# Two layers of graph, attention and experts on one core: routing norms ahead of the weight loads, an earlier fold of the projection weights, moments in two batches, fewer fillers

## The chip, the cores and the metric

One core of a Trainium2 chip runs the whole program. The metric is the time of one execution on the device in microseconds (us), as the median of several runs. Times inside the program are counted from the start of the profiled span.

## The reference

x is 3125 rows of 256 float32 values; there are 50000 edges (src, dst, weight). Two layers follow each other, and each adds two things to x.

```
xn = layernorm(x)
# layer 0, graph: quaternion linear map, then a weighted sum over edges,
support = [C @ A_h, D @ A_h + C @ B_h];  out[src] += support[dst] * weight
gnn0 = tanh(batchnorm(out))
# layer 0, mixer: linear attention, 8 heads of 32, then an MLP
q, k, v = split(xn @ Wqkv.T);  q, k = elu(.) + 1
t = q @ (k.T v) / (q . sum(k));  x1 = ln1(t + xn)
mix0 = ln2(gelu(x1 @ W1.T + b1) @ W2.T + b2 + x1)
x = x + gnn0 + mix0
# layer 0, experts: the best 2 of 8, softmax over the two scores
x = x + sum_e combine_e * (relu(xn' @ W1_e + b1_e) @ W2_e + b2_e)
# layer 1: graph attention over the first edges, and linear attention with
#          k and v normalised per head (4 heads of 64), wo, bo
# layer 1, experts: h = gelu(xn @ W1 + b1), the best 1 of 8 by h @ Wg, p_e * (h @ Wd_e + bd_e)
```

Everything is float32. Layer 1 projects the normalised rows with wk, wv and the graph's weight g_w. Since k and v are normalised per head of 64 columns, the kernel takes each head's mean out of the columns of wk and wv once ("folding"), and it multiplies g_w by the two attention vectors once, so that the projection gives the attention scores as eight more columns.

## The kernel before

Rows stand in T = 25 tiles of 128. The program is a chain of phases, each an `nc.Block` with one instruction list for each engine; between two blocks all engines meet, and a block ends when its last engine ends. Engines inside a block wait for each other by semaphores.

*graph0* (L365 to L1140). The 50000 edges are cut into 488 blocks of 128 (`EBLK`). For each block POOL gathers 128 rows of `support` (L540, an indirect DMA), ACT weighs the one-hot matrix (L582), PE multiplies (L1036) and DVE adds to the accumulator (L762). Beside this stream the mixer runs tile by tile. `plan()` (L294 to L362) writes the order out by hand: `put(stage, i, slot)` puts a stage of the mixer behind a block of the stream, and `pace(KV, t)`, `pace(QUERY, t)`, `pace(MLP, t)` give the slots of tile t; each engine walks the same plan and executes what is its own. MLP tiles stand at slot 340 + 4t, so the last one is at 436. The stages that matter here: `shift` (L905) adds the second norm's bias to x, five tiles at a time; `moments` (L776) turns row statistics into mean and variance with seven small operations, `moments_root` takes the square root on ACT, `moments_end` (L787) ends it; `last` (L912, L916) writes the second norm of two tiles into x; `spin` puts filler matmuls into the stream. Three sets of moments exist in the stream and the tail (k = 1 at the queries, k = 2 at slot 449, and the last behind the stream). After the stream, in the tail, PE runs `SPIN_TAIL` fillers (L1007), ACT takes tanh in parts (L659), and PE transposes tile after tile (L1127) and multiplies with the gate (L1130).

*rt0*, `phase_route0` (L1147). DVE takes the top two of eight scores, counts rows per expert (`sort_vector` L176, with two small matmuls of `sort_tensor` L266, L267), and places rows into 56 blocks of 128 rows (`FBLK0`) by one-hot matmuls (`invert_vector` L214, `invert_tensor` L253). ACT issues the eight loads of the second expert weights w2 (L1193, 1 MB each), then normalises 25 tiles (L1189), which SP stores (L1179); then it issues the bias loads. The first two norms stand ahead of one Exp (L1197), the rest behind it. PE ends with 36 fillers.

*ex0*, `phase_experts` (L1273). For each of 56 blocks POOL fetches the rows (L1258) and sends results; PE flips them (L1373), 32 matmuls give the hidden layer (L1248, ReLU on ACT L1324), 16 give the result (L1388). DVE turns the flipped rows (L1337), picks the block's first weights (L1344, L1345) and adds the bias (L1351). The order on DVE is turn and pick of block j + 2, then the result of block j. PE begins with 10 fillers. `pe.wait_ge(s_w2)` stands ahead of the second block's hidden matmuls.

*cp1*, `phase_combine_project` (L1519). SP loads wk, wv, g_w and the attention vectors (L1549, L1551), then the experts' rows y by groups (L1556). DVE folds (L1645 to L1653), then adds the experts' rows (L1661), takes statistics and moments (L1680), and per head variances (L1687) of the projected tiles. ACT normalises (L1603), PE transposes (L1744), projects (L1751, L1757) and sums key times value (L1763). PE begins with 46 fillers and waits for the fold (`s_fold`) before its first projection.

*ar1*, `phase_attend_route` (L1800), is attention, the first linear map of layer 1's experts and their routing; it uses the same sort helpers. *ex1*, `phase_experts1` (L1408), runs 32 blocks, with 12 fillers ahead of the first flip (L1471).

Fillers of all phases but graph0 come from `spin` (L258): a matmul of a zero tile into a bank that nobody reads. A float32 matmul is two passes on PE and two records in the trace, so 46 fillers are 92 records. `SPIN_SORT` = (14, 16) gives the fillers of `sort_tensor` and of `invert_tensor`, the latter for 25 columns.

## Time and profile before

| quantity | value |
|---|---|
| median of 3 runs | 1775.69 us (1774.57 to 1777.87) |
| profiled execution | 1782.45 us, its span 1780.70 us |
| PE busy | 1608.9 us, 90% |
| DVE, ACT, POOL busy | 1031.0, 815.5, 742.9 us |
| graph0 stream ends, rt0 starts | about 770 us, 819.2 us |
| ex0, cp1, ex1 start | 865.4, 1295.0, 1624.5 us |
| mean granted clock of PE | 0.958 of full speed |

### The profile page before, as it was taken

Reading aid. Unit: us, or ns where it says so; the run is one execution under the profiler, and the core shown is the slowest. Engines: PE = TensorE matmul, PEld = TensorE weight load, DVE = VectorE, ACT = ScalarE, POOL = GpSimd, SP = SyncE. Lnnn points to the kernel's source line nnn. Section 1 sums busy time; section 2 is a strip of 40 time slices with the busy share of each in tenths; the row PEclk is TensorE's granted clock in tenths of the full one; section 3 lists DMA queues with packets and bytes.
Section 4 is the critical chain, followed back from the end, with each engine's and each line's share of the span. In section 5 each row is a group of like instructions: output and inputs, shape, how many; then the busy total and the mean of one; then the engine's idle time right before and its main releaser. Section 6 shows DMA issues by size and latency. Waiting matters only on the chain. (4 is left out here: it accounts for less than half of the span.)

```text
span 1780.7 us, 29938 instructions
## 1 busy us (share of the span) xinstructions
PE 1608.9 (90%) x9271; PEld 1381.2 (78%) x9272; DVE 1031.0 (58%) x2279; ACT 815.5 (46%) x2466; POOL 742.9 (42%) x853
## 2 busy tenths in 40 slices
PE   3869889977888998998999999999789979998997
PEld 3847567755776777997899999999666669997886
DVE  6888886689888556857232223333168676624332
ACT  3329668845777775441322223322124446661110
POOL 1377766656767777710133333333200172001442
PEclk9969999988999999997999999999899989999999
DMA  5134623352336733426311111111077333233552
GB/s 157 49 100 107 104 86 90 89 81 78 100 91 189 198 107 98 93 24 199 110 32 35 34 34 35 35 35 35 14 216 182 108 70 123 104 120 136 178 173 91
DMA packets 98896, 175.49 MB, mean 99 GB/s; under 512 B 26166, under 2 KB 68101, under 8 KB 98529
## 3 DMA queue, kind: packets, MB, share of 16 engines
q0 software_dynamic: 36944, 105.34, 23.1%
q1 hardware_dynamic: 51994, 58.07, 10.1%
q10 hardware_dynamic: 9846, 10.70, 1.9%
q8 instruction: 57, 0.93, 0.2%
q14 instruction: 55, 0.44, 0.1%
HBM read 137.95 MB, written 38.03 MB: 99 GB/s over the span
## 5 line engine op out<-in xcount | busy, mean ns | idle before, releaser
L540 POOL DMA_INDIRECT g_rows<-support,g_idx x488 | 473.7, 971 | 212.1 <-issue 131.6
L1036 PE MATMUL banks<-g_rows,g_hot 128*128 128x256 f32 x976 | 293.2, 407 | 68.9 <-DVE g_acc L762 40.0
L1036 PEld LDWEIGHTS banks<-g_rows,g_hot 128*128 128x128 f32 x976 | 176.8, 199 | 133.4 <-issue 87.9
L762 DVE TENSOR_TENSOR g_acc<-g_acc,banks 128x256 f32 x488 | 204.2, 419 | 121.1 <-PE banks L1036 67.1
L1324 ACT ACTIVATE ex_hs<-banks,ex_b 128x128 f32<-128x128 f32 x448 | 121.6, 383 | 294.8 <-PE banks L1248 294.8
L1248 PEld LDWEIGHTS banks<-ex_xt,ex_w 128*128 128x128 f32 x1792 | 208.7, 192 | 4.5 <-issue 0.9
L1248 PE MATMUL banks<-ex_xt,ex_w 128*128 128x128 f32 x1792 | 209.3, 275 | 1.2 <-DVE ex_xt L1337 1.2
L1388 PE MATMUL banks<-ffn_w,ex_hs 128*128 x896 | 202.5, 379 | 0.0
L582 ACT ACTIVATE g_hot<-g_hot,g_recw 128x128 f32<-128x128 f32 x488 | 167.0, 392 | 76.6 <-DVE g_hot L756 76.6
L1388 PEld LDWEIGHTS banks<-ffn_w,ex_hs 128*128 128x128 f32 x896 | 166.0, 190 | 20.3
L988 PE MATMUL banks<-ffn_w 128*128 128x272 f32 (+1 forms) x640 | 176.9, 400 | 0.8 <-ACT ffn_w L593 0.8
L988 PEld LDWEIGHTS banks<-ffn_w 128*128 128x128 f32 x640 | 120.6, 194 | 32.3 <-ACT ffn_w L593 15.0
L1337 DVE COPY ex_xt<-banks 128x256 f32<-128x256 f32 x56 | 23.8, 424 | 183.7 <-PE banks L1373 183.7
L591 ACT ACTIVATE ffn_w<-ffn_w 128x136 f32<-128x136 f32 (+1 forms) x320 | 109.8, 391 | 34.6 <-DVE ffn_w L733 34.5
L1424 POOL DMA_INDIRECT ex_hin<-hidden,token x32 | 30.7, 960 | 205.0 <-SPq L1414 142.4
L1485 PE MATMUL banks<-f_wd,ex_hs 128*128 x512 | 115.7, 379 | 0.0
L593 ACT ACTIVATE ffn_w<-ffn_w 128x136 f32<-128x136 f32 (+1 forms) x320 | 109.5, 390 | 0.0
L1485 PEld LDWEIGHTS banks<-f_wd,ex_hs 128*128 128x128 f32 x512 | 94.9, 190 | 11.7
L260 PE MATMUL banks<-zeros 128*128 128x256 f32 x374 | 88.9, 400 | 7.3 <-PEq L386 4.5
L1248 PE MATMUL banks<-ar_xt,f_w 128*128 128x128 f32 x800 | 94.6, 277 | 0.0
L1248 PEld LDWEIGHTS banks<-ar_xt,f_w 128*128 128x128 f32 x800 | 92.6, 194 | 0.0
L260 PEld LDWEIGHTS banks<-zeros 128*128 128x128 f32 x374 | 75.3, 203 | 19.2 <-issue 7.9
(405 smaller groups left out, 2611.5 us busy)
## 6 DMA issues: line engine op xcount, KB each, us to landing
hidden<-ar_ht SPq DMA_DIRECT2D x25, 512.0 KB, 2.9
ffn_w<-in_f_w SPq DMA_DIRECT2D x8, 1024.0 KB
ffn_w<-in_f_w ACTq DMA_DIRECT2D x8, 1024.0 KB, 12.0
f_wd<-in_f_wd SPq DMA_DIRECT2D x8, 1024.0 KB, 7.8
g_rows<-support,g_idx POOLq DMA_INDIRECT x488, 2.8
cp_y<-results SPq DMA_DIRECT2D x10, 512.0 KB, 7.6
graph<-cp_gr SPq DMA_DIRECT2D x25, 130.0 KB, 2.9
support<-g_td SPq DMA_DIRECT2D x25, 128.0 KB, 1.7
```

The source lines that it names most:

```text
L260: pe.matmul(half, m.zeros[:, 0:P], m.zeros[:, :], start=fresh, stop=fresh)
L540: pool.indirect_dma_start(out=rows[j % RING][:, :], out_offset=None, in_=d.support, in_offset=bass.IndirectOffsetOnAxis(ap=idx[:, j:j + 1] ...
L582: act.activation(h, h, ACT.Identity, scale=recw[:, j:j + 1]).then_inc(s_hot, 1)
L591: act.activation(p[:, u, 0, :], p[:, u, 1, :], ACT.Identity, scale=packed[:, i * PB + u:i * PB + u + 1])
L593: ins = act.activation(p[:, u, 1, :], p[:, u, 1, :], ACT.Identity, scale=wcol[:, i * PB + u:i * PB + u + 1])
L762: dve.tensor_tensor(a, a, out_bank[j % 6].unsqueeze(1), ALU.add).then_inc(s_add, 1)
L988: ins = pe.matmul(perm[:, 0:2 * nb], lane_of(i)[:, u, :], flat_pay_of(i)[:, u * 2 * nb:(u + 1) * 2 * nb], start=c == GCOL0[g], stop=c == G ...
L1036: pe.matmul(out_bank[j % 6], hot[j // EB % 3][:, j % EB, :], rows[j % RING][:, :], start=True, stop=True).then_inc(s_sum, 1)
L1248: ins = pe.matmul(hp[q // 4][:, q % 4 * P:q % 4 * P + P], w1[:, h, q * P:q * P + P], xt[:, h, :], start=h == 0, stop=h == CH - 1)
L1324: ins = act.activation(hs[s][:, q, :], hp[s][q // 4][:, q % 4 * P:q % 4 * P + P], function, bias=b1[s][:, q:q + 1])
L1388: ins = pe.matmul(yp[s][:, 0:C], hs[s][:, q, :], w2[:, bass.ds(e, 1), q, :], start=q == 0, stop=q == HC - 1)
L1485: ins = pe.matmul(yp[j % 2][:, 0:C], hs[j % 2][:, q, :], m.wd[:, bass.ds(e, 1), q, :], start=q == 0, stop=q == HC - 1)
```

## The change

- graph0: the moments of the second norm are taken in two batches, tiles 0 to 15 at slot 414 and tiles 16 to 24 at slot 449. `last` of tiles 0 to 15 moves to slots 417 to 445, the rest stays at 451 to 455. The five `shift` move from slots 416 to 432 to slots 334 to 350. The tail's fillers go from 24 to 17. The tile of Wqkv becomes a tile shared by the program, `m.kvg`.
- The fillers of the sort helpers go from (14, 16) to (6, 8).
- rt0: ACT issues the bias loads first, then norms 0 to 7, Exp, norms 8 to 24, and then four w2 loads; the other four w2 loads are issued by SP behind the row stores. Eight slots for normalised rows instead of six. 14 end fillers instead of 36.
- ex0: SP loads wk, wv, g_w and the attention vectors at the start; DVE folds them after the result of block 1, in smaller linked steps. 6 fillers instead of 10.
- cp1: no weight loads, no fold and no wait for it; 12 fillers instead of 46.
- ar1: 4 fillers instead of 7; some tiles share memory. ex1: 8 fillers instead of 12.

```diff
-SPIN_TAIL = 24
-SPIN_SORT = (14, 16)
+SPIN_TAIL = 17
+SPIN_SORT = (6, 8)
...
     for k in range(5):
-        put("shift", k, pace(MLP, T - 1) - 20 + 4 * k)
-    for i in range(0, T, 2):
-        put("last", i, min(pace(MLP, T - 1) + 15 + i // 2, EBLK))
+        put("shift", k, pace(QUERY, T - 1) + 14 + 4 * k)
+    half = NORMED0[1]
+    for i in range(0, half, 2):
+        put("last", i, pace(MLP, half - 1) + 17 + 2 * i)
+    for i in range(half, T, 2):
+        put("last", i, pace(MLP, T - 1) + 15 + (i - half) // 2)
...
-    for k, slot in ((1, pace(QUERY, T - 1) + 10), (2, pace(MLP, T - 1) + 13)):
+    for k, slot in ((1, pace(QUERY, T - 1) + 10), (2, pace(MLP, half - 1) + 14), (3, pace(MLP, T - 1) + 13)):
...
                     elif stage == "last":
                         both = range(i, min(i + 2, T))
-                        if i == 0:
-                            dve.wait_ge(s_mix2, T)
+                        dve.wait_ge(s_mix2, max(both) + 1)
...
-                        if i == 2:
-                            dve.wait_ge(s_st2, T)
-                        moments()
+                        if i > 1:
+                            dve.wait_ge(s_st2, NORMED0[i - 1])
+                            dve.wait_ge(s_raw, NORMED0[i - 1])
+                        moments(part_of(i))
```

rt0, on SP and ACT:

```diff
                 sp.dma_start(d.normed0[t * P:(t + 1) * P, :], xs[t % NORMED][:, :]).then_inc(s_kept[t % NORMED], 16)
+            for e in range(X // 2):
+                sp.dma_start(w2[:, e, :, :], d.f0_w2[e, :, :].rearrange("(h p) o -> p h o", p=P)).then_inc(m.s_w2, 16)
...
-            for e in range(X):
-                act.dma_start(w2[:, e, :, :], d.f0_w2[e, :, :].rearrange("(h p) o -> p h o", p=P)).then_inc(m.s_w2, 16)
-            for t in range(2):
+            act.dma_start(m.b1_all[:, :, :], d.f0_b1).then_inc(s_bias, 16)
+            act.dma_start(m.b2[:, :, :].rearrange("p e c -> p (e c)"), ...
+            for t in range(8):
                 norm(t)
             act.wait_ge(s_diff, 1)
             act.activation(m.prob[:, :, 1], top[:, :, 1], ACT.Exp).then_inc(s_exp, 1)
-            for t in range(2, T):
+            for t in range(8, T):
                 norm(t)
...
+            for e in range(X // 2, X):
+                act.dma_start(w2[:, e, :, :], d.f0_w2[e, :, :].rearrange("(h p) o -> p h o", p=P)).then_inc(m.s_w2, 16)
...
-            spin(pe, m, m.psum[4][:, 0:C], 36)
+            spin(pe, m, m.psum[4][:, 0:C], 14)
```

ex0, on DVE; the code taken out of cp1 did the same with each of the two 512-column products in one operation:

```diff
+            def fold():
+                link = Chain(dve, s_folding)
+                dve.wait_ge(s_kvg, 16 * 5)
+                heads = lambda i: m.kvg[:, :, i * C:i * C + C].rearrange("p k (h c) -> p k h c", h=H1)
+                for i in range(2):
+                    ins = dve.tensor_reduce(centre[:, :, i * H1:(i + 1) * H1], heads(i), AX.X, ALU.add)
+                link(ins)
+                link(dve.tensor_scalar(centre[:, :, :], centre[:, :, :], 1.0 / D1, None, ALU.mult))
+                for i in range(2):
+                    dve.tensor_tensor(heads(i), heads(i), centre[:, :, i * H1:(i + 1) * H1].unsqueeze(3).to_broadcast([P, CH, H1, D1]), ALU.subtract)
+                for u in range(2):
+                    for h in range(CH):
+                        link(dve.tensor_tensor(scaled[:, :], m.kvg[:, h, 2 * C:3 * C], attn[:, u, :], ALU.mult))
+                        link(dve.tensor_reduce(m.kvg[:, h, 3 * C + (1 - u) * H1:3 * C + (2 - u) * H1],
+                                               scaled[:, :].rearrange("p (h c) -> p h c", h=H1), AX.X, ALU.add))
...
                 result(j, s, k)
+                if isinstance(j, int) and j == 1:
+                    fold()
```

`link` makes the next DVE instruction wait until the linked one has ended.

## Rows read from the trace of the kernel before

**Rows 1.** The page's costliest groups: busy us, mean ns, idle before.

```profile
L260 PE MATMUL banks<-zeros 128*128 128x256 f32 x374 | 88.9, 400 | 7.3 <-PEq L386 4.5
```

**Rows 2.** Table by stretches: PE, PEld, DVE, ACT, POOL busy, clock, DMA share, GB/s.

```profile
712.80:770.00 57.20, 57.18 (x344) 51.71 (x345) 41.00 (x102) 21.56 (x63) 37.71 (x38) 1.00 0.52 90
788.80:792.60 3.80, 3.80 (x38) 3.79 (x37) 3.17 (x10) 3.80 (x5) 0.00 (x0) 1.00 0.00 0
792.60:814.20 21.60, 21.60 (x113) 21.60 (x112) 14.21 (x39) 1.67 (x3) 0.00 (x0) 0.50 0.00 1
...
1295.00:1317.70 22.70, 22.14 (x96) 19.04 (x97) 13.49 (x40) 2.58 (x5) 0.37 (x2) 0.94 0.75 225
1318.00:1417.00 99.00, 93.06 (x442) 63.12 (x441) 75.55 (x233) 47.89 (x129) 0.00 (x0) 1.00 0.59 162
```

**Rows 3.** Gathers of POOL by group, 655:700, 712.8:746, 746:770; the additions of L905.

```profile
L540 POOL DMA_INDIRECT g_rows<-support,g_idx x34 | 35.5, 1044 | 10.4 <-issue 8.5 <-PE banks L1036 1.8
...
L540 POOL DMA_INDIRECT g_rows<-support,g_idx x26 | 26.8, 1031 | 7.9 <-issue 7.6 <-PE banks L1036 0.3
...
L540 POOL DMA_INDIRECT g_rows<-support,g_idx x13 | 12.3, 944 | 5.3 <-issue 3.0 <-PE banks L1036 2.3
...
L905 DVE TENSOR_TENSOR x<-x,g_lnrow x5: 1474/1474/1475, 669.5 to 693.5; 128x1280 f32<-128x1280 f32 x5
```

**Rows 4.** Timeline of the graph's tail: start us, duration us, engine, line, what.

```profile
784.71 4.26 PE L1007 MATMUL banks<-zeros 128*128 128x256 f32 x19
...
784.55 8.23 ACT L659 ACTIVATE g_mix<-g_mix,g_aff 128x640 f32<-128x640 f32 x10
```

**Rows 5.** Timeline of rt0, and the DMA rates of 819:866 in 40 slices.

```profile
838.43 1.09 ACT L1189 ACTIVATE rt_xs<-x,nmr,rstd 128x256 f32<-128x256 f32 x2 [21.84 <-issue]
...
839.06 18.46 SPq L1179 DMA_DIRECT2D normed<-rt_xs  x25
...
827.94 0.16 DVE L192 SCALAR_TENSOR_TENSOR rt_small<-rt_small,banks 128x8 f32<-128x8 f32 x1 [1.97 <-PE banks L267]
...
848.07 17.05 PE L260 MATMUL banks<-zeros 128*128 128x256 f32 x72
...
GB/s 15 172 317 371 371 376 348 350 348 346 351 347 347 349 350 348 349 349 348 349 357 382 382 381 187 220 107 123 226 267 279 249 239 131 290 307 334 58 0 0
```

**Rows 6.** Timeline of ex0's start and fourth block; the gathers' landing (DMA issues, 865.4:872).

```profile
866.38 0.98 POOL L1258 DMA_INDIRECT ex_xin<-normed,ex_token  x1 [0.79 <-POOL ex_token L1255]
...
ex_xin<-normed,ex_token POOLq DMA_INDIRECT x2, 2.8
...
870.26 0.38 PE L1373 MATMUL banks<-ident,ex_xin 128*128 128x128 f32 x2
...
894.59 0.42 DVE L1337 COPY ex_xt<-banks 128x256 f32<-128x256 f32 x1 [3.37 <-PE banks L1373]
...
895.66 1.23 DVE L1345 COPY ex_w<-ffn_w 128x2048 f32 x1
...
894.28 3.62 PE L1388 MATMUL banks<-ffn_w,ex_hs 128*128 x16
```

**Rows 7.** Timeline of cp1's start.

```profile
1302.60 1.28 DVE L1645 TENSOR_REDUCE cp_centre<-cp_w 128x8 f32<-128x512 f32 x2 [7.46 <-DMA cp_attn<-in_g_ar]
...
1307.73 1.00 DVE L1661 SCALAR_TENSOR_TENSOR x<-cp_y,prob,x 128x256 f32<-128x256 f32 x2
...
1318.19 0.18 DVE L1680 RECIPROCAL rstd<-scratch 128x3 f32<-128x3 f32 x1 [1.27 <-ACT scratch L1597]
...
1322.59 0.67 DVE L1687 TENSOR_REDUCE cp_headvar<-cp_square 128x8 f32<-128x512 f32 x1
...
1296.03 20.91 PE L260 MATMUL banks<-zeros 128*128 128x256 f32 x92
```

**Rows 8.** Timeline of ar1's and ex1's starts.

```profile
1423.22 0.87 DVE L1972 SCALAR_TENSOR_TENSOR ar_r<-ar_r,ar_cols,banks 128x256 f32<-128x256 f32 x2 [2.73 <-DMA ar_bo<-in_bo]
...
1624.51 7.59 PE L260 MATMUL banks<-zeros 128*128 128x256 f32 x24 [2.13 <-PEq L1814]
```

More of the change, by code:

```diff
@@ L459, in phase_graph0, with part_of @@
         first_pay = [flat[:, s * FPAY:(s + 1) * FPAY] for s in range(4)]
+        def part_of(k):
+            return slice(0, T) if k < 2 else slice(NORMED0[k - 2], NORMED0[k - 1])
         def lane_of(i):
@@ L549, in _, with root @@
             act.dma_start(m.x[0:LAST, T - 1, :], d.x[(T - 1) * P:N, :]).then_inc(s_x[5], 16)
-            def root(k):
+            def root(k, q=slice(0, T)):
                 act.wait_ge(s_var, k + 1)
-                act.activation(m.scratch[:, 3, :], m.scratch[:, 2, :], ACT.Sqrt).then_inc(s_std, 1)
+                act.activation(m.scratch[:, 3, q], m.scratch[:, 2, q], ACT.Sqrt).then_inc(s_std, 1)
             def norm(a, t, out, sem):
@@ L617, in _ @@
                     elif stage == "moments_root":
-                        root(i)
+                        root(i, part_of(i))
                     elif stage == "mlp_norm":
@@ L661, in _ @@
             act.activation(aff[:, 3, :], aff[:, 2, :], ACT.Sqrt)
-            root(3)
+            root(4)
         @block.vector
@@ L774, in build_support, with moments @@
                 ins.then_inc(s_built, 1)
-            def moments():
-                dif, dev, var = (m.scratch[:, i, :] for i in range(3))
-                even, odd = m.stats[:, :, 0:3], m.stats[:, :, 3:6]
+            def moments(q=slice(0, T)):
+                dif, dev, var = (m.scratch[:, i, q] for i in range(3))
+                even, odd = m.stats[:, q, 0:3], m.stats[:, q, 3:6]
                 dve.tensor_tensor(dif, even[:, :, 1], odd[:, :, 1], ALU.subtract)
                 dve.tensor_tensor(dev, even[:, :, 2], odd[:, :, 2], ALU.add)
-                link(dve.tensor_tensor(m.mean[:, :], even[:, :, 1], odd[:, :, 1], ALU.add))
-                dve.tensor_scalar(m.mean[:, :], m.mean[:, :], 0.5, None, ALU.mult)
+                link(dve.tensor_tensor(m.mean[:, q], even[:, :, 1], odd[:, :, 1], ALU.add))
+                dve.tensor_scalar(m.mean[:, q], m.mean[:, q], 0.5, None, ALU.mult)
                 dve.scalar_tensor_tensor(out=var, in0=dif, scalar=0.25, in1=dif, op0=ALU.mult, op1=ALU.mult)
@@ L785, in moments, with moments_end @@
                 dve.tensor_tensor(var, var, dev, ALU.add).then_inc(s_var, 1)
[L787 removed]
+            def moments_end(k, q=slice(0, T)):
                 dve.wait_ge(s_std, k + 1)
[L789 to L790 removed]
+                link(dve.reciprocal(m.rstd[:, q], m.scratch[:, 3, q]))
+                dve.scalar_tensor_tensor(out=nmr[:, q], in0=m.mean[:, q], scalar=-1.0, in1=m.rstd[:, q],
                                          op0=ALU.mult, op1=ALU.mult).then_inc(s_mom, 1)
@@ L907, in _ @@
                         both = range(i, min(i + 2, T))
-                        if i == 0:
-                            dve.wait_ge(s_mix2, T)
+                        dve.wait_ge(s_mix2, max(both) + 1)
                         for t in both:
                             past(dve, s_x2, t - 1)
-                            dve.scalar_tensor_tensor(out=ta[t % 2][:, :], in0=mix[:, t, :], scalar=m.mean[:, t:t + 1], in1=lnrow[:, 0, :],
+                            dve.scalar_tensor_tensor(out=flat2(tb[t % 2])[:, 0:C], in0=mix[:, t, :], scalar=m.mean[:, t:t + 1], in1=lnrow[:, 0, :],
                                                      op0=ALU.subtract, op1=ALU.mult).then_inc(s_scaled, 1)
@@ L1291, in phase_experts, with _ @@
             w1, b1 = [m.f1_w1] * SLOTS, [m.f1_b1] * SLOTS
+        attn = sb("attn", [P, 2, C])
+        scaled = sb("scaled", [P, C])
+        centre = sb("centre", [P, CH, G])
         flip, yp, hp = m.psum[0:2], m.psum[2:4], [m.psum[4:6], m.psum[6:8]]
+        @block.sync
+        def _(sp):
+            for i, a in enumerate((d.wk, d.wv, d.g_w)):
+                sp.dma_start(m.kvg[:, :, i * C:i * C + C], a.rearrange("(h p) o -> p h o", p=P)).then_inc(s_kvg, 16)
+            for u, a in enumerate((d.g_al, d.g_ar)):
+                sp.dma_start(attn[:, u, :], a.rearrange("h c -> (h c)").rearrange("(a c) -> a c", a=1).to_broadcast([P, C])).then_inc(s_kvg, 16)
         @block.gpsimd
@@ L1519, in phase_combine_project @@
 def phase_combine_project(nc, m, d):
-    s_w, s_chain, s_fold, s_comb, s_stats, s_var, s_std, s_moments = m.sems("cp1", "w chain fold comb stats var std moments")
+    s_chain, s_comb, s_stats, s_var, s_std, s_moments = m.sems("cp1", "chain comb stats var std moments")
     s_normed, s_flipped, s_turned, s_kv, s_gr, s_square, s_held, s_headvar, s_headstd, s_heads, s_sum = m.sems(
```

65 lines of the change are left out of this document (21 added, 44 removed).

## The prediction

> **What bounds the kernel now.** I read the page first: the PE is busy nine tenths of the span, but 374 of its records are L260, matmuls of zeros that only fill time, 88.9 us of them [rows 1]. The share of PE therefore says little. Where fillers stand on the path, the next question is which other engine or transfer is late at the same place. The chain of waits on the page is empty for this kernel, so I went to the table by stretches [rows 2] and then to the timelines of each engine at the six places that the diff touches [rows 3 to 8]. The reader is to see three kinds of place. In the graph phase the gather stream of POOL sets the pace up to block 448 and the PE after it: from 712.8 to 770 us PE has 57.18 of 57.20 us of work [rows 2]. At three phase starts and ends a run of fillers ends last: 72 passes that end routing at 865.12, 92 passes up to 1316.94 in the combine phase, 24 up to 1632.1 before the last experts [rows 5, 7, 8]. And in the blocks of the first experts PE is full and DVE has slack.
>
> The profiled execution is 1782.45 us, 1.75 more than its span of 1780.70. The median of the timed runs, 1775.69, lies 6.76 us (0.38%) under it. I make the sum on the profiled execution and take its difference off the median.
>
> **Graph phase, stream.** Three edits move DVE work. (a) Five additions of L905, 1.474 us each, leave slots 416 to 432, where POOL is the bound. There a gather issue takes 1.044 us in the mean instead of 0.944: 34 x 0.100 = 3.4 us lost, nearly all of it beside these five [rows 3]. They go to slots 334 to 350, where I read the stream as waiting for an unpacking step anyway. Taken at nothing there: -3.4; if that cover is missing it comes back whole. (b) Eight of thirteen pairs of `last` go from slots after 451 to slots 417 to 445. Their price on POOL is read where they stand now: 26 x (1.031 - 0.944) = 2.3 us for 13 pairs, 0.17 a pair [rows 3]. Eight pairs put 1.4 us on the POOL-bound stretch. What they leave behind is a PE-bound stretch with its own fillers [rows 2], so nothing comes back there. (c) One more set of moments: seven small operations and two more on DVE, a square root with a table load out and back on ACT. A table load is 1.28 us wherever one shows; two of them stand in front of the edge weighing of ACT. With the small operations of some 0.2 us each I bound this by 0 (POOL runs blocks ahead) and 4.1 (all of it in series), and take 1.9, near the middle, since no row here shows which engine is late. Sum: -3.4 + 1.4 + 1.9 = -0.1, taken as 0; bounds -2 and +5.
>
> Here a page bears on (a): the Trainium skill, "SBUF — State Buffer", section "Who interferes with whom", tells of a probe in which a two-input tensor operation did not stall a DMA issued by GpSimd. By that the move would give nothing, and the stream would come to +3.3. The row disagrees: the gathers' mean is 10% longer in the stretch of the five additions, so I go by the row.
>
> **Tail of the graph phase.** SPIN_TAIL 24 to 17 takes 14 passes off. Nineteen took 4.26 us [rows 4], 0.224 each: 3.1 us. The flips wait for tanh parts of ACT, of which ten take 8.23 us from 784.55 [rows 4], so the second is done at 786.2. PE then starts at 786.3 rather than 788.8: **-2.5**. Bounds: -1 if flips catch up with tanh (0.82 us a part against 0.62 us a tile), -4 if the higher clock lasts longer into the loop.
>
> **Routing.** Now ACT issues eight 1 MB loads before its first normalisation, which starts at 838.43 after 21.84 us of issuing; 25 row stores follow and take 18.46 us from 839.06 [rows 5]. After, norms start near 820.5. 25 x 0.55 us + 1.3 for the table load end at 835.5, with stores at the same pace. Then w2: 8.4 MB at the 349 GB/s of the plateau [rows 5] is 24.0 us, landed by 860. Neither ends the phase. Its end is the fillers: PE starts them at 848.07 and needs 17.05 us for 72 [rows 5]. After: the wait of DVE on the count matmuls (1.97 us, behind 28 filler passes) [rows 5] is about halved with 12 passes, so all comes 1.0 us sooner, 847.1. At 0.224 a pass 72 passes are 16.1, so about 1.0 was lost to the low clock at their start; 28 passes take 6.3 + 1.0 and some 0.2 more for the lower activity ahead: 7.5. End 854.6 against 865.12: -10.5. Bounds -12 (end of DVE's table, 851) and -8.6 (issue of w2 on two queues as slow as now).
>
> **Start of the experts.** Now the gather is issued at 866.38 and lands 2.8 us later; fillers cover it and the first flip is at 870.26, 4.85 after the start at 865.41 [rows 6]. After, fillers end 3.1 us into the phase and the flip waits for the gather, which shares the queues with the last megabytes of w2 and 1 MB of projection weights. Between 3.8 us (no contention) and 6.2 (behind all of w2); I take 6.0, since the DMA engines are full: +1.1. PE idles 3 us ahead of it; I add 1.0 for a low clock in its first matmuls, bounds 0 and 3.8 (one block's 32 passes twice as long). **-8.4** for both phases together.
>
> **The fold beside the experts.** Its present form runs from 1302.60 to 1307.73, 5.1 us [rows 7]. The new one does the last four wide operations as eight halves of about 0.40, each waiting for the one before: 2.5 + 0.2 + 2.5 + 1.6 less overlaps, about 6.2 us, after the second block's result. DVE's slack is its idle of 3.37 us ahead of the turn, and 0.6 us from the end of the weight copy (895.66 + 1.23 = 896.9) to the end of the PE's L1388 (897.5 by its issue times) [rows 6]: 4.0. So PE stalls 6.2 - 4.0 = 2.2, once, and I add 0.4 for the clock: **+2.6**. Bounds +1 and +4. The five loads are issued on SP, which has nothing else at that time.
>
> **Combine phase.** Now DVE waits 7.46 us for the attention weights, folds, and first combines at 1307.73 [rows 7]. After, y's first group is at the head of SP's queue; the same queue delivered its first half megabyte by 1298.2, so DVE begins at 1298.4: 9.3 sooner. A wait of 1.27 us for ACT goes too [rows 7], as ACT was then busy with PE's late flips. DVE reaches the first head sums 10.6 sooner (1322.59 before) [rows 7]. The 92 fillers end at 1316.94; 24 passes end at 1302 and are not last. PE then idles about 1.5 us, and 4 us more before the first products; 0.8 for the clock: **-9.8**, bounds -11 and -8.
>
> **Last phases.** The 7 fillers ahead of L2174 stand beside a 2.73 us wait of DVE for the bias [rows 8]: 0. The sort's fewer fillers are matched by DVE; +0.2 for the clock. Before the last experts 24 passes take 7.59 us [rows 8] and hide five gathers; with 16 of them the first gather (landed about 1629.2) is last: **-1.5**, bounds 0 and -2.
>
> Sum: 0 - 2.5 - 8.4 + 2.6 - 9.8 + 0.2 - 1.5 = -19.4. Profiled: 1763.0. Median: 1756.3.
>
> **Rivals.** *The clock falls in the gaps.* After the pause ahead of the combine phase the granted clock is 0.94 in the mean, in the tail loop 0.50 for 21.6 us [rows 2]. Fewer fillers leave PE idle at the start of the experts, ahead of the first products and ahead of the last experts. If each starts at 1.2 GHz, two blocks' hidden matmuls (3.8 us each) double, about +3.8 above what I took, and 1.5 each in the other two places: +6.8, so 1763.1. The Trainium skill, "TensorE: Matmul & The Clock Gate", section "Why this matters for your kernels", warns of just such idle gaps between bursts. For it: the tail. Against: most of the new gaps are short beside the pauses that lowered the clock here.
>
> *The graph stream takes the new work in series.* ACT's table loads and the pairs add up and the additions of L905 lose cover: +5, so 1761.3. For it: POOL-bound slots. Against: the sum already holds half of the moments' price, and L905 leaves for slots ahead of the bound.
>
> *Loads are late, so routing's gain stays small.* If row stores keep the present pace of 18.46 us, w2 starts at 843 and is in at 867; the second block's matmuls wait for it: routing and start together give 4 instead of 8.4, so 1760.7.
>
> *Slower: the projection runs at the low clock.* The tail loop shows it: PE full and yet 0.50 for all of it, 0.191 us a record (21.60/113) against 0.100 (3.80/38) at full clock [rows 2]. If the clock falls in the two idle gaps ahead of the first products and the light mix of the projection does not win it back, each of 25 tiles costs 3.3 us more (3.7 us now). It passes the gain after 6 tiles; all 25 would be +82, 1839. Against: the same mix, PE busy 94%, is granted 1.00 for all of 1318 to 1417 [rows 2]. Here the skill's same page, section "Part 4: PE-mode transpose", says that transposes don't count as busy; the tail loop, mostly transposes, agrees, and the projection has few.
>
> **How the numbers follow.** Forecast 0.53, clock 0.21, stream 0.12, late loads 0.08, projection slow 0.03, something unseen 0.03 (shared out). The likeliest is 1756.3, by itself 1750 to 1762. The rivals on the same side lie at 1761 to 1763, and the clock with one other at 1768; all low bounds at once give about 1745, all high ones about 1771, and neither is likely. Range 1747.5 to 1767. A measurement tells 0.2%, 3.6 us, from nothing. Faster needs less than 1772.1: 0.94 of the cases. Within 0.2%: 0.02, a part of the projection case and of the unseen. Slower: 0.04.
>
> **What would show it.** Right: first norm of routing near 820.5, w2's issues after the last norm, the last fillers ending about 35 us into the phase rather than 46; one stall of 2 to 3 us of PE in the blocks of the experts, about 25 to 32 us in; the first combine about 3.5 us after its phase's start; first products 10 us sooner in their phase; tail flips 2.5 us sooner after the last tanh part. Wrong: PE at 0.5 in the first blocks or in the projection; POOL's mean gather above 1.04 in slots 414 to 448, or a longer span up to the tail; DMA releasing the second block. If the graph stream gives more than 3 us either way, or a stretch at half clock lasts over ten, the forecast fails.

## The result and the profile after

| | before | changed |
|---|---|---|
| median | 1781.32 us (17 runs, 1774.57 to 1787.95) | 1772.19 us (17 runs, 1763.18 to 1776.69) |
| profiled execution | 1782.45 us | 1763.18 us |
| its span | 1780.7 us | 1761.5 us |
| mean granted clock | 0.958 | 0.956 |

The ratio is 0.9945, with a 95% interval of 0.9928 to 0.9961: the change makes the kernel 9.8 us faster (7 to 13), or 9.1 by the medians. Forecast were 19.4, and a time of 1756.3. The time lies 15.9 us above the forecast, from two sources. The three runs of before that the forecast was hung on (median 1775.69) were among its faster ones: over 17 runs the median is 5.6 us higher. And the gain is 10.3 us smaller than forecast.

The two profiled executions differ by 19.3 us, which looks like the forecast to a tenth. It isn't. The table takes both traces apart between the same instructions, with a second trace of each kernel beside them (from the experiments below). All values are us, each the difference of two starts on the timeline (the second row counts from the end of the last addition).

| stretch | before | before, 2nd | changed | changed, 2nd | forecast |
|---|---|---|---|---|---|
| stream, block 100 to 487 | 537.1 | 537.2 | 537.7 | 537.3 | 0 |
| last block to first flip of the tail | 15.9 | 15.9 | 13.6 | 13.6 | -2.5 |
| tail: 25 tiles | 24.9 | 21.6 | 15.0 | 20.1 | 0 |
| routing, start to the next phase | 46.2 | 46.2 | 34.5 | 35.8 | -10.5 |
| experts, start to second flip | 9.4 | 9.4 | 15.4 | 14.5 | +2.1 |
| fifth flip to sixth (the fold) | 7.25 | 7.24 | 11.58 | 11.55 | +2.6 |
| combine, start to first products | 29.7 | 29.8 | 19.6 | 19.8 | -9.8 |
| first products to last | 92.4 | 91.7 | 94.8 | 95.7 | 0 |
| last experts, first gather to end | 155.6 | 156.2 | 155.8 | 155.2 | -1.5 |

The tail of the graph phase took 9.9 us less in the profiled execution of the changed kernel, and nothing in the change explains that. It differs from execution to execution, by where in the loop the granted clock falls; I call it the lottery of the clock below. What decides where it falls is not shown by any run here.

The table by stretches for the tail of the changed kernel (columns as in [rows 2]):

```profile
788.20:804.20 16.00, 15.58 (x150) 15.52 (x150) 15.31 (x47) 7.90 (x10) 0.00 (x0) 1.00 0.00 1
```

and for the tail of its second trace, which `after_again` left:

```profile
786.50:795.70 9.20, 9.20 (x90) 9.20 (x91) 8.58 (x26) 7.82 (x10) 0.00 (x0) 1.00 0.00 0
795.70:808.00 12.30, 11.95 (x62) 11.85 (x61) 8.84 (x25) 0.00 (x0) 0.00 (x0) 0.50 0.00 1
```

The same 150 records take 16 us at a granted clock of 1.00. Where the clock falls in the middle, the loop goes on at half speed, as in [rows 2] of before, where it fell after 3.8 us. Without the tail's tiles the two profiled executions differ by 9.3 us, and the two second traces (spans 1777.7 and 1765.8) by 11.9 - 1.5 = 10.4. That agrees with the 9.1 to 9.8 us of the timed runs.

**Routing** went as forecast. ACT's first norm and SP's stores, in the timeline of the changed kernel:

```profile
810.36 4.04 ACT L1198 ACTIVATE rt_xs<-x,nmr,rstd 128x256 f32<-128x256 f32 x8 [3.53 <-PEq L390]
...
810.99 16.64 SPq L1186 DMA_DIRECT2D normed<-rt_xs  x25
827.67 13.78 SPq L1188 DMA_DIRECT2D ffn_w<-in_f_w  x4
```

The phase starts at 809.5, so the first norm stands 0.9 us into it, against 19.2 in [rows 5]. The fillers at the end:

```profile
836.51 7.18 PE L260 MATMUL banks<-zeros 128*128 128x256 f32 x28
844.44 2.83 PE L260 MATMUL banks<-zeros 128*128 128x256 f32 x12 [0.75 <-PEq L1161]
851.80 0.54 PE L1411 MATMUL banks<-ident,ex_xin 128*128 128x128 f32 x2 [4.53 <-DMA ex_xin<-normed,ex_token]
852.86 6.67 PE L1257 MATMUL banks<-ex_xt,ex_w 128*128 128x128 f32 x32 [0.52 <-DVE ex_xt L1357]
```

28 passes take 7.18 us (forecast 7.5). The last two rows are the first miss: PE waits 4.53 us for the first gather, and then the 32 passes of the first hidden layer take 6.67 us, at half clock (0.55 from 852.86 to 859.5). The kernel before does them in 3.84:

```profile
871.16 3.84 PE L1248 MATMUL banks<-ex_xt,ex_w 128*128 128x128 f32 x32 [0.52 <-DVE ex_xt L1337]
```

The gather was issued 1 us into the phase and its landing took over 5 us. The DMA issues and rates of 844 to 852 in the changed kernel show beside what:

```profile
DMA packets 2689, 2.79 MB, mean 349 GB/s; under 512 B 64, under 2 KB 2656, under 8 KB 2688
...
kvg<-in_wk SPq DMA_DIRECT2D x1, 256.0 KB, 10.8
...
ex_xin<-normed,ex_token POOLq DMA_INDIRECT x2, 6.4
```

and the rates of 842 to 860 in 40 slices when the engines come free, near 857:

```profile
GB/s 348 346 353 339 360 335 357 341 355 348 344 355 339 360 353 360 339 353 391 310 348 339 357 387 307 346 348 355 337 362 296 184 184 9 0 0 0 0 0 0
```

**The fold** makes one stall, as forecast, but a longer one. Timeline of DVE and PE, changed kernel:

```profile
875.67 1.27 DVE L1382 TENSOR_REDUCE ex_centre<-kvg 128x8 f32<-128x512 f32 x2
...
881.70 0.42 DVE L1390 TENSOR_REDUCE kvg<-ex_scaled 128x4 f32<-128x256 f32 x1
882.46 0.42 DVE L1357 COPY ex_xt<-banks 128x256 f32<-128x256 f32 x1 [0.34 <-DVE kvg L1390]
...
884.89 5.44 PE L1257 MATMUL banks<-ex_xt,ex_w 128*128 128x128 f32 x32 [2.47 <-DVE ex_w L1365]
```

From 875.67 to 882.12 the fold holds DVE for 6.45 us (6.2 in the forecast). PE waits 2.47 (2.2 in the forecast) and then works 5.44 us on what takes 3.73 elsewhere: the clock after the gap costs 1.7 where 0.4 was taken.

**Combine.** Its first combine stands 3.5 us into the phase, as forecast (12.7 in [rows 7]), and the first products come 10.1 us sooner. But the products then take 2.4 to 3.3 us longer than in the first trace of before. DVE, ACT, PE and SP of the changed kernel:

```profile
1287.46 1.01 DVE L1677 SCALAR_TENSOR_TENSOR x<-cp_y,prob,x 128x256 f32<-128x256 f32 x2 [3.41 <-DMA cp_y<-results]
...
1312.32 0.39 ACT L1662 ACTIVATE cp_gr<-banks 128x264 f32<-128x264 f32 x1 [5.00 <-DMA logit_l<-cp_gr]
...
1314.18 0.71 PE L1779 MATMUL banks<-cp_kn,cp_vn 128*128 128x129 f32 x4 [2.94 <-DVE cp_vn L1715]
...
1298.64 0.60 SPq L1599 DMA_DIRECT2D project_col<-in_k_b  x1
1299.28 3.55 SPq L1587 DMA_DIRECT2D cp_y<-results  x4
...
1303.95 2.23 SPq L1607 DMA_DIRECT2D graph<-cp_gr  x1
```

ACT may write a tile of the graph table only when the store two tiles earlier has landed, and SP reaches the first of these stores at 1303.95, behind its other loads. In the kernel before it stood here:

```profile
1321.24 0.35 SPq L1576 DMA_DIRECT2D graph<-cp_gr  x1
```

That is 26.3 us into the phase, 3.5 us ahead of the first products; now it is 20.1 us in, 0.4 us behind them. The products got 10 us ahead, the stores 6. From the second products to the third it now takes 6.8 us, where before it took 3.7. A second stall, from the fifth to the sixth, stands in both kernels (5.8 us now, 7.2 before).

**Last experts.** 16 passes ran at the low clock and took 6.00 us; the second block's gather is then late:

```profile
1605.09 6.00 PE L260 MATMUL banks<-zeros 128*128 128x256 f32 x16 [2.21 <-PEq L1829]
1610.92 1.04 PE L1509 MATMUL banks<-ident,ex_hin 128*128 128x128 f32 x8
1613.77 0.41 PE L1509 MATMUL banks<-ident,ex_hin 128*128 128x128 f32 x2 [1.81 <-DMA ex_hin<-hidden,token]
```

The 1.6 us won at the first flip ([rows 8]: 24 passes, 7.59 us) are given back there.

### The profile page after: what moved, and what is told of

It reads as the page before. It is cut to its first block and busy times, and to the rows that moved or that the text cites. A ratio compares the mean times of both kernels' runs of the same rounds, so it can differ in the third digit from the quotient of the medians.

```text
span 1761.5 us, 29511 instructions
## 1 busy us (share of the span) xinstructions
PE 1566.3 (89%) x9043; PEld 1338.3 (76%) x9044; DVE 1030.8 (59%) x2292; ACT 817.0 (46%) x2469; POOL 742.8 (42%) x853
## 5 line engine op out<-in xcount | busy, mean ns | idle before, releaser
L1257 PEld LDWEIGHTS banks<-ex_xt,ex_w 128*128 128x128 f32 x1792 | 213.1, 196 | 7.3 <-issue 3.8
L1257 PE MATMUL banks<-ex_xt,ex_w 128*128 128x128 f32 x1792 | 213.8, 279 | 3.7 <-DVE ex_w L1365 2.5
L1426 PEld LDWEIGHTS banks<-ffn_w,ex_hs 128*128 128x128 f32 x896 | 166.2, 190 | 20.1
L995 PEld LDWEIGHTS banks<-ffn_w 128*128 128x128 f32 x640 | 120.6, 194 | 32.0 <-ACT ffn_w L600 14.8
L1273 POOL COPY ex_slot<-dest 128x1 int32 (+1 forms) x56 | 10.2, 182 | 189.2 <-DVE ex_ys L1371 189.2
L1481 ACT ACTIVATE ex_hs<-banks 128x512 f32<-128x512 f32 x32 | 19.1, 597 | 137.4 <-PE banks L1509 137.4
## 6 DMA issues: line engine op xcount, KB each, us to landing
ffn_w<-in_f_w ACTq DMA_DIRECT2D x4, 1024.0 KB, 12.6
```

The costliest lines, as they stand in the source:

```text
L995: ins = pe.matmul(perm[:, 0:2 * nb], lane_of(i)[:, u, :], flat_pay_of(i)[:, u * 2 * nb:(u + 1) * 2 * nb], start=c == GCOL0[g], stop=c == G ...
L1257: ins = pe.matmul(hp[q // 4][:, q % 4 * P:q % 4 * P + P], w1[:, h, q * P:q * P + P], xt[:, h, :], start=h == 0, stop=h == CH - 1)
L1426: ins = pe.matmul(yp[s][:, 0:C], hs[s][:, q, :], w2[:, bass.ds(e, 1), q, :], start=q == 0, stop=q == HC - 1)
```

## The experiments

**A second trace of each kernel.** `after_again` and `before_again`, without an edit.

> The changed kernel once more, for a second trace. Theory: the profiled execution of the changed kernel (span 1761.5) had luck in the tail of the graph phase: its 25 transpose tiles took 15.0 us there against 24.9 us in the kernel before, as the granted clock stayed at 1.00 for 16 us of the tail instead of 3.8. An ordinary execution then has a tail of 23 to 25 us and a span near 1770, and the ratio of the timed runs is 0.993 to 0.996. Rival: fewer fillers ahead of the tail keep the clock up, the tail takes about 15 us again, the span is near 1762 and the missing time of the timed runs is elsewhere.

Measured: median 1768.66 us (8 runs, 1760.14 to 1773.84), ratio 0.9932 (0.9906 to 0.9958). The profiled execution (span 1765.8) has a tail of 20.1 us, between theory and rival. The kernel before had a median of 1782.20 in the same session, that is, in runs taken beside these on the same chip (18 runs), so here the change gave 13.5 us and not 9.1: by the medians its size is known to some 4 us only.

> The kernel before once more, for a second trace of it. Theory: its tail has the same lottery as the changed kernel's (15 to 26 us for the 25 tiles, by where the clock falls), so this execution's tail may be anything between, and all other stretches repeat within 1.5 us (routing 46.2, the experts 412.5, combine 120 to 122). Rival: its tail is 25 us again, and the lottery belongs to the change.

Measured: 1779.60 us (12 runs, 1774.51 to 1783.22), ratio 1.0003 to the other runs of the same kernel in its session (median 1778.01). Its tail, in the table by stretches:

```profile
786.00:796.30 10.30, 10.30 (x88) 9.89 (x87) 6.83 (x21) 8.32 (x11) 0.00 (x0) 1.00 0.01 2
796.30:810.00 13.70, 13.70 (x72) 13.70 (x72) 9.39 (x26) 0.00 (x0) 0.00 (x0) 0.50 0.00 0
```

21.6 us. Over the traces with transposes in the tail (these and two more below) it took 24.9 and 21.6 us with the old number of fillers, 15.0, 20.1, 25.6 and 25.8 with the new one. The lottery belongs to both kernels. Every other stretch of before repeats within 0.9 us.

**The tail without the lottery.** `tail_matmul` is the changed kernel, `before_matmul` the kernel before, each with

```diff
-                    ins = pe.transpose(m.psum[4 + t % 4][:, h * P:h * P + P], turned[:, h, t * P:(t + 1) * P], m.ident[:, :])
+                    ins = pe.matmul(m.psum[4 + t % 4][:, h * P:h * P + P], turned[:, h, t * P:(t + 1) * P], m.ident[:, :], start=True, stop=True)
```

> The changed kernel with the 50 transposes of the graph's tail written as matmuls with the identity as moving operand. Theory: transposes leave the clock to fall, matmuls hold it at 1.00; a tile then takes about 0.75 us instead of 1.17 at the low clock, and the tail's 25 tiles 18 to 19 us in every execution, so the timed runs lose some 5 us and their spread shrinks. Rival: the clock falls all the same (the phase is too thin for it) and the tail takes 25 us or more.

> The kernel before with the tail's transposes written as matmuls, the pair to tail_matmul (1768.1). With the tail at 21.8 us in both, the difference of the two is the change without the tail's lottery. Theory: the lottery is alike in both kernels, so this one runs at 1778 to 1779 with a narrow spread, and the change is worth 10 us. Rival: the tail favours the changed kernel (its fillers end sooner), the kernel before has its 25 us in most executions, and this one comes to 1776 or less, so the change is worth 8 or less.

Measured: `tail_matmul` 1768.09 us (6 runs, 1766.84 to 1770.43), `before_matmul` 1777.26 (11 runs, 1775.96 to 1779.99). The tail of `tail_matmul`:

```profile
785.80:807.60 21.80, 21.80 (x195) 21.80 (x196) 17.65 (x47) 7.83 (x10) 0.00 (x0) 1.00 0.00 1
```

The clock stays at 1.00 for all 25 tiles, and the tail takes 21.8 us in both kernels, and in the three further traces with this edit below. The spread of the timed runs falls from 13.5 us to 3.6 and from 13.4 to 4.0 (with 6 and 11 runs for 17). The size was off: the two matmuls in float32 leave four records of a tile where the two transposes leave two, so a tile takes 0.89 us and not 0.75 (transposes: 0.62 at full clock, 1.17 at half). The change without its lottery is worth 1777.26 - 1768.09 = 9.2 us by the medians and 7.9 by the two traced spans (1774.1 and 1766.2). The two kernels were timed in different sessions, though, whose medians of the kernel before are 1776.7 and 1782.2, so this does not fix the size better than the other pairs do. The Trainium skill, "TensorE: Matmul & The Clock Gate", section "Part 4: PE-mode transpose", says that transposes don't count as busy for the clock. These rows agree: a loop that is fully busy in both forms kept the clock in five traces of five with matmuls, and in one of six with transposes.

**Half the transposes, and the old places in the stream.** `old_half` is the changed kernel with `shift`, `moments` and `last` where they were, and in the tail only h = 0 as a matmul.

```diff
-NORMED0 = (0, 16, T)
+NORMED0 = (0, T, T)
...
-        put("shift", k, pace(QUERY, T - 1) + 14 + 4 * k)
+        put("shift", k, pace(MLP, T - 1) - 20 + 4 * k)
...
+                    if h == 0:
+                        ins = pe.matmul(...)
+                    else:
                         ins = pe.transpose(...)
```

> The changed kernel with the old places of the moments, the last pairs and the shifts in the stream (one batch at slot 449), and in the tail one of the two transposes of a tile as a matmul. Stream: theory that the three moves cancel, from block 100 to block 487 it takes 537.1 us as before and 537.1 to 537.7 after; rival: the changed places cost 1 us or more and this one is shorter by that. Tail: theory that one matmul in two keeps the clock at 1.00, a tile takes 0.75 us and the tail 18.6; rival: half the transposes are enough to lose the clock and the tail takes 22 to 28.

Measured: 1764.32 us (6 runs, 1762.11 to 1767.12). Its tail:

```profile
786.00:805.80 19.80, 18.75 (x169) 18.66 (x168) 18.94 (x53) 6.99 (x9) 0.00 (x0) 1.00 0.00 1
```

19.0 us from first to last flip at a clock of 1.00: one matmul in two is enough. The stream takes 536.2 us with the old places. With the new ones it took 536.8 to 537.7 over nine traces, with the old ones in the kernel before and its variants 536.9 to 537.2 over four. The three moves cancel within a microsecond, but not as the forecast put it. Gathers of POOL by group in the changed kernel, 575:610 and 655:700:

```profile
L547 POOL DMA_INDIRECT g_rows<-support,g_idx x24 | 26.0, 1085 | 10.3 <-issue 5.5 <-PE banks L1043 4.8
...
L547 POOL DMA_INDIRECT g_rows<-support,g_idx x36 | 34.6, 962 | 11.0 <-issue 8.5 <-PE banks L1043 2.4
```

The slow gathers went with the additions (1044 ns to 962 where they left, 1085 where they are now), 24 x 0.14 = 3.4 us again. There was no cover: counted from block 100, POOL issues the gather of block 400 at 433.9 to 435.5 us in the five traces with the old places and at 437.1 to 438.1 in the nine with the new, 2.9 later in the mean. By block 432 the old places have paid the same (477.4 and 477.8 in the mean), and at the last block it is 550.3 and 550.5. So the additions cost their 3 us wherever they stand, and the moved pairs and the added set of moments together cost 0.2. The Trainium skill, "SBUF — State Buffer", section "Who interferes with whom", also says that an instruction of DVE with two inputs in SBUF contends with a GpSimd instruction that reads SBUF. That rule, and not the probe that I weighed in the forecast, is the one the rows agree with.

**One half of the change at a time.** `fewer_only` is `before_matmul` with every filler count of the change and nothing else of it; `moves_only` is `tail_matmul` with every filler count of before.

```diff
-SPIN_TAIL = 24
-SPIN_SORT = (14, 16)
+SPIN_TAIL = 17
+SPIN_SORT = (6, 8)
...
-            spin(pe, m, m.psum[4][:, 0:C], 36)
+            spin(pe, m, m.psum[4][:, 0:C], 14)
```

> The kernel before, tail as matmuls, with every filler count of the changed kernel and nothing else of it. Theory: the fillers covered other chains and only their surplus comes back: routing ends with SP's row stores at 863.7 on the time scale of before instead of 865.1 (-1.4), the tail -2.5, the combine phase still starts its combines after the fold and gives 0 to -1, the experts' starts lose 0 to 2 to the clock: 3 to 5 us under before_matmul. Rival: the fillers were the bound by themselves and 10 us come.

> The changed kernel with all filler counts of the kernel before and the tail as matmuls: the moves without the thinning. Theory: the fillers end last where they were, routing 46 us as before, the combine phase's first products at about 26 us of the phase instead of 29.7 (its 92 filler passes end 22 us in), the fold's stall of 4.3 is paid: 1774 to 1776 beside before_matmul's 1777.3 and fewer_only's 1773.3, so neither half of the change gives the 9 us, both together do. Rival: the moves carry most of the gain, 1770 or less.

Measured: `fewer_only` 1773.29 us (12 runs, 1768.40 to 1774.69), 4.0 under `before_matmul`. `moves_only` 1787.24 (12 runs, 1782.23 to 1792.07), ratio 1.0054 (1.0036 to 1.0073): 9.2 slower than before in its session and 10.0 slower than `before_matmul`, where 1 to 3 faster was expected. The timelines of PE, first of `fewer_only`, routing's end:

```profile
842.44 7.96 PE L260 MATMUL banks<-zeros 128*128 128x256 f32 x28
858.42 4.18 PE L260 MATMUL banks<-zeros 128*128 128x256 f32 x9 [8.02 <-PEq L1154]
```

then of `moves_only`, the combine phase:

```profile
1297.50 21.61 PE L260 MATMUL banks<-zeros 128*128 128x256 f32 x92
1318.94 0.38 PE L1760 MATMUL banks<-ident,cp_xs 128*128 128x128 f32 x2
```

In `fewer_only` the fillers of routing end at 850.4 and PE waits 8.0 us for the block to end, as SP's stores run until 852.5 and the 1 MB bias load, issued at 851.4 behind the norms, lands 5.8 us later: routing takes 42.9 us, 3.3 less (1.4 expected), the combine phase 0. In `moves_only` the loads are early and the fillers still end last in routing: 46.3 us. In the combine phase the first products stand 30.5 us in, where 26 was expected and before has 29.8, and the whole is 121.5 us beside 120.6 in `before_matmul`. The experts pay 5.4 for the gather and the fold. So each half alone gives little or costs, and the gain of the two phases needs both: routing takes 34.5 to 35.8 us and the combine phase 114.5 to 115.6 in the two traces of the changed kernel. The traced spans of `moves_only` and `before_matmul` differ by 6.4 us; each was the fastest execution of its runs. Where the other 3.6 us between the medians lie is not settled, as only one execution has a trace.

**Fold in two parts, and small loads later.** `split_late` does the centring after block 0's result and the attention products after block 1's; it issues the twelve small loads of the combine phase behind the stores of tile 5.

```diff
-                if isinstance(j, int) and j == 1:
-                    fold()
+                if isinstance(j, int) and j == 0:
+                    centred()
+                if isinstance(j, int) and j == 1:
+                    scored()
```

> Two edits of the changed kernel in two phases that a barrier separates. (1) The fold beside the experts in two parts, the centring after the result of block 0 and the attention products after the result of block 1. Theory: PE stalls only because 6.1 us of fold exceed DVE's slack of 4 us in one block; split, each part fits, the fifth flip stands 7.25 us after the fourth and not 11.6, and 4.3 us come back. Rival: the stall comes from the low clock after the pause or from the shared data, and at least 2 us stay. (2) The twelve small loads of the combine phase go behind the stores of tile 5 on SP's queue. Theory: ACT waits 5.0 and 2.1 us for the stores of the graph table because these stores stand behind the small loads and y's loads on SP, so the sum from the first products to the last falls from 94.8 us by 3. Rival: the stores wait for the data of y and of the layer's weights, and the order of the small loads gives under 1 us. Both right: 7 us under the changed kernel.

Measured: 1769.46 us (8 runs, 1767.80 to 1773.43). Its PE timeline across the blocks where the stall was:

```profile
882.42 3.73 PE L1257 MATMUL banks<-ex_xt,ex_w 128*128 128x128 f32 x32
885.99 0.38 PE L1416 MATMUL banks<-ident,ex_xin 128*128 128x128 f32 x2
886.21 3.62 PE L1431 MATMUL banks<-ffn_w,ex_hs 128*128 x16
889.66 3.73 PE L1257 MATMUL banks<-ex_xt,ex_w 128*128 128x128 f32 x32
```

No wait, no half clock, 7.24 us a block: all 4.3 us come back, so the slack of one block (4 us) was the reason. The second edit failed. The products take 99.1 us, not 92, and ACT's waits for the stores of the table total 16.8 us in six (changed kernel 15.5 in six, before 8.0 in three). The early stall was gone, and the twelve loads made a later one: they stand on SP's queue from 1327.7 to 1335.8, and the next store of the table only behind them. With the tail at 25.6 us in its trace the two edits' 4.3 and -3.4 don't show in the time.

**More fillers at three starts.** `fillers_back`.

```diff
-            spin(pe, m, hp[0][0][:, 0:C], 6)
+            spin(pe, m, hp[0][0][:, 0:C], 18)
...
-            spin(pe, m, kvp[0][:, 0:C], 12)
+            spin(pe, m, kvp[0][:, 0:C], 30)
...
-            spin(pe, m, yp[0][:, 0:C], 8)
+            spin(pe, m, yp[0][:, 0:C], 12)
```

> The changed kernel with more fillers at three phase starts: 18 instead of 6 ahead of the experts, 30 instead of 12 in the combine phase, 12 instead of 8 ahead of the last experts. Theory that the clock is what was lost there: hidden matmuls of the first block take 3.8 us instead of 6.7 (-2.9), the projection of tile 1 takes 2.0 instead of 3.4 (-1.4, of which products show at most 1), and the last experts' fourth flip stands 14.2 us after the first instead of 16.0 (-1.7): 3 to 5 us in all. Rival: the fillers end later than the data and cost what they save, 0 within 1 us.

Measured: 1772.91 us (9 runs, 1768.51 to 1775.02), no gain. By phase the answer differs. The experts' second flip comes 12.9 us after the start instead of 13.9 to 15.4: the clock was worth 1 to 2.5 us there (the first hidden layer takes 3.84 us). The last experts give 0.2 to 0.8. The combine phase loses 3.9, its first products at 23.6 us instead of 19.7, as 60 passes end later than the data. Both theories hold, each in its place. The products take 95.1 us here although the early stall is gone (the first store is 3.6 us ahead of them again): two later steps take 6.8 and 6.9 us instead of 3.7. So the early stall is not all of what lengthens this stretch.

**The starts.** `starts` is `tail_matmul` with the split fold, w2 loads 6 and 7 issued on SP only after both first gathers have landed (and the wait for w2 ahead of the first result), and the twelve small loads on POOL's queue. The projection weights, which SP loads behind w2, come later with them, and 8 fillers stand ahead of the experts instead of 6.

```diff
+            for u in range(SLOTS):
+                sp.wait_ge(s_load[u], 16)
+            for e in range(6, X):
+                sp.dma_start(w2[:, e, :, :], d.f0_w2[e, :, :].rearrange("(h p) o -> p h o", p=P)).then_inc(m.s_w2, 16)
...
-                    sp.dma_start(m.p_key[q, i, q], v.rearrange("(a c) -> a c", a=1).to_broadcast([D1, D1])).then_inc(m.s_project, 16)
+                    pool.dma_start(m.p_key[q, i, q], v.rearrange("(a c) -> a c", a=1).to_broadcast([D1, D1])).then_inc(s_small, 16)
```

> The changed kernel with the tail as matmuls, the fold in two parts, the last two w2 loads issued only after the first two gathers have landed (the wait for w2 moved ahead of the first result, 8 fillers instead of 6), and the twelve small loads of the combine phase issued by POOL. Theory: the first flip of the experts is late because its gather shares the DMA engines with w2; it then stands 4 us after the phase's start instead of 7.8 and the second 8.5 instead of 14.4; the early stalls of the products go, first to last products in 91 to 92 us instead of 94 to 95.7. With 4.3 from the fold: 11 to 13 us under tail_matmul's 1768.1, so 1755 to 1758. Rival: w2 is then late for the first result by as much, and the graph stores wait for the data of other loads and not for SP's issues; only the fold's 4.3 come, 1763 to 1764.

Measured: 1757.38 us (4 runs, 1757.22 to 1758.31), ratio 0.9900 (0.9882 to 0.9919), 10.7 under `tail_matmul` (10.5 by the traced spans). PE's timeline:

```profile
850.59 3.69 PE L260 MATMUL banks<-zeros 128*128 128x256 f32 x16 [0.75 <-PEq L1161]
854.64 0.44 PE L1420 MATMUL banks<-ident,ex_xin 128*128 128x128 f32 x2 [0.36 <-DMA ex_xin<-normed,ex_token]
...
860.17 3.84 PE L1257 MATMUL banks<-ex_xt,ex_w 128*128 128x128 f32 x32 [0.52 <-DVE ex_xt L1361]
...
866.75 3.72 PE L1435 MATMUL banks<-ffn_w,ex_hs 128*128 x16 [2.22 <-ACT ex_hs L1348]
```

The first flip stands 4.5 us into the phase instead of 7.9, the second 9.1 instead of 14.0, and the hidden layers run at 3.84 us. That is the contention shown: without w2 and the projection weights in flight the gather is in time. Of the 4.9 us 2.6 go again, as the first result waits 2.2 us (the row names ACT's hidden tile, which had been done; what came last is w2: the DMA engines moved 349 GB/s until 866.7). The products take 90.3 us, ACT's waits for the stores 5.5 in four, and the early stall is gone. With what `split_late` did, this shows that the small loads ahead of the stores on SP's queue made that stall.

**Two versions from this.** `best_two` is `starts` with the tail half as matmuls and 12 fillers ahead of the last experts; `best_one` leaves only one w2 load for after the gathers.

```diff
-            for e in range(6, X):
+            for e in range(7, X):
```

> As starts (two w2 loads behind the first gathers) with one of two transposes in the tail as a matmul and 12 fillers ahead of the last experts. Theory: the tail gives 2.9 more (19.0 instead of 21.85), the last fillers 0 to 1: 1754 to 1755. Rival: the edits' gains don't add, 1757.

> As best_two with only one w2 load behind the first gathers. Theory: in starts the first result waited 2.2 us for w2; with one load late that wait goes and the gathers still land early, so 2 us less than best_two, 1752 to 1753. Rival: the seventh load is still in flight when the gathers are issued, the first flip stands 2 to 3 us later, and it is no better.

Measured: `best_two` 1758.30 us (6 runs, 1755.26 to 1762.87), `best_one` 1754.03 (6 runs, 1752.78 to 1756.54), ratio 0.9858 (0.9834 to 0.9882), 24 to 27 us under before and 15 to 18 under the changed kernel. From the experts' start to their last matmul it takes 413.3 us against 414.8 in `best_two`, 422 in the changed kernel and 412.5 before. With the seventh load in flight the first flip stands 5.3 us into the phase and not 4.5, and the wait ahead of the first result falls from 2.37 us to 0.25. Their tails are 19.0 us both. That `best_two` isn't below `starts` in its median is a miss that I can't place: its traced execution (span 1753.4) is 2.3 us below that of `starts`, about as expected, and the others were slower. The two were timed in different sessions.

## Why the prediction was wrong, point by point

Three steps failed above all: the time that the sum starts from, the start of the experts, and the stretch of products in the combine phase, for which the sum has no term at all.

- **Which time to start from.** The sum was taken off 1775.69, the median of three. Later medians of the same kernel, of 12 to 23 runs each, lie from 1776.7 to 1782.2, as its tail alone moves by 3 us or more between executions. This is 5.6 of the 15.9 us. The forecast read the low clock of the tail loop as a fixed property of the kernel, and even used it as evidence; it should have been priced as a spread. The 6.76 us between the profiled execution and the median of three was the hint of it.
- **Stream, 0.** Measured +0.6 and +0.2: right in the sum, and by luck. The cover for L905 in its new place, -3.4, was read wrong: the additions cost 2.9 us there as well. The pairs and the moments, +1.4 and +1.9, cost 0.2 together. Two misses of 3 us took each other away.
- **Tail, -2.5.** Measured -2.4 up to the first flip. Behind it the lottery moves the tail by more than that.
- **Routing, -10.5.** Measured -11.7 and -10.4. The fillers end last (843.7), as forecast; the nearest behind them is SP with its last issue of w2 (841.5), then DVE's table (839.8).
- **Start of the experts, +2.1.** Measured +6.0 and +5.0; this step failed. Two terms were small. The gather was taken as landed 6.0 us into the phase and PE started on it at 7.8. The low clock after that gap was priced at 1.0 and cost 2.8 (6.67 against 3.84 us), 1.7 in the second trace. The upper bound of the first, 6.2, didn't hold it: it was drawn from w2 alone, and the DMA engines were full until about 857, 47 us after routing's start and not 41. 1 to 2.5 us of the miss could be had with fillers (`fillers_back`), all of it up to the second flip with w2 behind the gathers (`starts`), where 2.6 us come back as the wait for w2.
- **Fold, +2.6.** Measured +4.3. The mechanism was right and the stall too (2.47 against 2.2); the term of the clock was mis-sized, 0.4 against 1.7.
- **Combine, -9.8.** To the first products -10.1 and -9.9: right. What failed is what comes behind them, +2.4 and +3.3, which the sum took as nothing without a reason given. The forecast looked at SP's queue for the first load only. It didn't go on to ask what the queue owes to a phase that now runs 10 us ahead of it.
- **Attention, +0.2**: -0.6 and +0.1. **Last experts, -1.5**: +0.2 and -0.4. The forecast took the first gather as the last thing; the second gather is, 1.8 us late.

Off by: starts +3.4 (mean of two), fold +1.7, products +2.9, last experts +1.4, together 9.4; routing, combine and attention came out 1.2 better, stream and tail 0.5 worse. That makes 8.7 beside the 10.3 us of the medians, which hold the lottery of the tail as well. The rival "the clock falls in the gaps" named the right places (1.7 to 2.8 us at the start of the experts, a projection of 3.43 us for 1.98 ahead of the first products, 16 passes in 6.00 us ahead of the last experts), and had a chance of 0.21 at -12.6; the sign of it that the forecast gave, PE at 0.5 in the first blocks, stood in the trace. It did not name the fold; and it missed the products, where the early stall came from a queue. The rival of the slow projection didn't come: the clock fell for 3.4 us ahead of the first products and was back.

## What to carry to other kernels

When a stage is moved forward, read on along each queue that serves it: its stores and the next gathers were in time only because the stage had been late. Fillers on TensorE and early loads must be changed together, as each hides the other's end (one half of this change gave 4 us, the other cost 9 to 10, both gave 9). Take two traces before a stretch at half clock is called a property of the kernel, and price every gap that the thinning opens at the gap plus the next burst at half speed.

## What the runs showed of the hardware that was not expected

- A fully busy loop of transposes kept the clock in one execution and lost it at different tiles in five: 15.0 to 25.8 us for the same 25 tiles. One matmul for every second transpose held it at 1.00 in all three traces (19.0 us), at 0.78 us a tile.
- A gap of 2.47 us on PE, the stall of the fold, was followed by a burst that began at half clock in all six traces that have it (5.34 to 5.44 us for 3.73). Gaps of 2.22 and 2.37 us ahead of the first result, in `starts` and `best_two`, were not: the next burst took 3.72 us in both, and 3.71 in `best_one`, where the gap was 0.25.
- An indirect gather of 128 rows, 2.8 us to landing when alone [rows 6], took 6.4 in the median of two beside 349 GB/s of other loads.
